# Moving half of a coupling update from GpSimd to VectorE and two normalisations from VectorE to ScalarE

### What does this kernel compute?

```python
def _L0_ffn_ref(x, ...):                       # on the normalised x
    gf = _global_net(x.mean(axis=1, keepdims=True), ...)
    out = x
    for _ in range(3):
        tf = _coupling_net(out, ...)           # 256 -> 256 -> 128 -> 64 -> 1, sigmoid
        combined = 0.7 * gf + 0.3 * tf
        coupling = 0.1 + adaptive_range * (combined - 0.5) * 2.0
        out = out + coupling * _twist(out)
    return out

x = x + jnp.tanh(g_xattn[0]) * _L0_xattn_ref(_layernorm(x), ctx_1024, ...)
x = x + jnp.tanh(g_ffn[0]) * _L0_ffn_ref(_layernorm(x), ...)
x = x + jnp.tanh(g_xattn[1]) * _L1_xattn_ref(ctx_1024, _layernorm(x), ...)   # 16 heads, 77 keys
x = x + jnp.tanh(g_ffn[1]) * _L1_ffn_ref(_layernorm(x), ...)                 # 8 experts, top 2
```

### What was edited?

VectorE does the first 256 columns of update 11, with `cs` (512 columns that are free by then) as its scratch, between the softmax subtractions of tiles 0 and 1; GpSimd does only the last 256 columns of update 11, and update 10 whole as before. The two row blocks of the last group that lie in the first half wait for VectorE's part instead of GpSimd's. The normalisations of tiles 2 and 3 of the second cross-attention leave VectorE: ScalarE does them, for which VectorE makes the shifts of the first group of tiles (`mean_shifts(5)`) where it only waited before. The wait of every later normalisation on ScalarE counts that one more set of shifts.

```diff
@@ -523,7 +523,7 @@
             def update(n):
 
                 g, c = ffn_group(n), tt[n % 2]
-                at = slice(G4 // 2 if n < 10 else 0, G4)
+                at = slice(0 if n == 10 else G4 // 2, G4)
                 x0, x1 = st_x[:, 0, g, at], st_x[:, 1, g, at]
                 if n < 10:
                     pool.wait_ge(q["f_a4"], n + 3)
@@ -532,7 +532,7 @@
                     pool.wait_ge(q["f_tanh"], n + 1)
                     pool.wait_ge(q["f_upd"], n + 4)
                     pool.wait_ge(q["f_half"], 2)
-                    seq(nc.gpsimd.tensor_scalar(c, c, cpl[:, 0:1], cpl[:, n - 9:n - 8], ALU.mult, ALU.add))
+                    seq(nc.gpsimd.tensor_scalar(c[:, at], c[:, at], cpl[:, 0:1], cpl[:, n - 9:n - 8], ALU.mult, ALU.add))
                 nc.gpsimd.tensor_tensor(u0[:, at], c[:, at], x1, ALU.mult).then_inc(q["f_prod"], 1)
                 nc.gpsimd.tensor_tensor(u1[:, at], c[:, at], x0, ALU.mult).then_inc(q["f_prod"], 1)
                 pool.wait_ge(q["f_prod"], 2 * (n - 7))
@@ -869,7 +869,10 @@
             def to_row(n, j, bank):
 
                 g = ffn_group(n)
-                pe.wait_ge(q["f_upd"], 2 * NG + n + 5)
+                if n == 3 and j < 2:
+                    pe.wait_ge(q["f_half"], 3)
+                else:
+                    pe.wait_ge(q["f_upd"], 2 * NG + n + 5)
                 for m in range(KD):
                     last = tr(ps[:, bank, P * m:P * m + P], st_x[:, m, g, P * j:P * j + P])
                 last.then_inc(q["f_bt"], 1)
@@ -1678,7 +1681,7 @@
             def columns_norm(i, k):
 
                 tile = tile_of(i, k)
-                act.wait_ge(q["a_shift"], 2 * i + k - 3)
+                act.wait_ge(q["a_shift"], 2 * i + k + 1)
                 if isinstance(tile, int):
                     act.wait_ge(q["a_xn"], 2 * i + k)
                 at = slice(tile, tile + 1) if isinstance(tile, int) else bass.ds(tile, 1)
@@ -1692,8 +1695,9 @@
             ev_columns(0, 1, a=False)
             nc.scalar.activation(gw[:, 2:3], mhalf[:, 0:1], ACT.Exp)
             ev_q(0, 1)
+            columns_norm(0, 2)
             exps(0, 0, "a", HD ** -0.5)
-            step1(0, 1, p2=False, xn1=False)
+            step1(0, 1, p2=False)
             step1(1, 0)
             step1(1, 1)
             step1(2, 0)
@@ -2146,14 +2150,20 @@
             def update_half(n):
 
                 g, b = ffn_group(n), n % 2
-                dve.wait_ge(q["f_a4"], 9 + b)
-                at = slice(0, G4 // 2)
-                x0, x1 = st_x[:, 0, g, at], st_x[:, 1, g, at]
-                seq.mark(v.tensor_tensor(u0[:, at], tt[b][:, at], x1, ALU.mult))
-                seq(v.tensor_tensor(u1[:, at], tt[b][:, at], x0, ALU.mult))
-                v.tensor_tensor(x0, x0, u0[:, at], ALU.add)
-                v.tensor_tensor(x1, x1, u1[:, at], ALU.subtract).then_inc(q["f_half"], 1)
-                dve.wait_ge(q["f_half"], b + 1)
+                at, half = slice(0, G4 // 2), slice(G4 // 2, G4)
+                x0, x1, c = st_x[:, 0, g, at], st_x[:, 1, g, at], tt[b][:, at]
+                if n < 10:
+                    dve.wait_ge(q["f_a4"], 9 + b)
+                    d0, d1 = u0[:, at], u1[:, at]
+                else:
+                    dve.wait_ge(q["f_tanh"], n + 1)
+                    d0, d1 = cs[:, at], cs[:, half]
+                    seq(v.tensor_scalar(c, c, cpl[:, 0:1], cpl[:, n - 9:n - 8], ALU.mult, ALU.add))
+                seq.mark(v.tensor_tensor(d0, c, x1, ALU.mult))
+                seq(v.tensor_tensor(d1, c, x0, ALU.mult))
+                v.tensor_tensor(x0, x0, d0, ALU.add)
+                v.tensor_tensor(x1, x1, d1, ALU.subtract).then_inc(q["f_half"], 1)
+                dve.wait_ge(q["f_half"], min(n - 7, 3))
 
             def ffn_out(n, u, bank, turn):
 
@@ -2179,7 +2189,7 @@
             ffn_out(1, 0, 1, 2)
             variances(5)
             ffn_out(0, 1, 4, 3)
-            dve.wait_ge(q["rstd_done"], 6)
+            mean_shifts(5)
 
 
             def ffn_row(n, j, bank, turn):
@@ -2227,11 +2237,10 @@
             ffn_out(1, 1, 4, 4)
             variances(6)
             soft(0, 0, "a")
-            xn0(0, 2, "a")
+            update_half(11)
             soft(0, 1, "a")
             dve.wait_ge(q["a_exp"], 1)
             v.tensor_reduce(den[:], sc[0].rearrange("p (h t) -> p h t", h=H), AX.X, ALU.add).then_inc(q["a_den"], 1)
-            xn0(0, 3, "a")
             mean_shifts(6)
 
             def between(i, k, norms):
```

### Where does the old version spend its time?

One profiled execution on the slowest core, in us unless ns is written; L12 is line 12 of the kernel. 1 busy time (PEld: TensorE's weight loads), 2 busy tenths in 40 slices (PEclk: granted clock), 3 DMA queues, 4 the chain that ended last, 5 costly groups with the idle time before them and its releaser, 6 DMA issues. The chain is left out here.

```text
span 682.0 us, 12362 instructions
## 1 busy us (share of the span) xinstructions
PE 656.8 (96%) x4078; PEld 445.1 (65%) x4079; DVE 391.9 (57%) x980; ACT 307.5 (45%) x581; POOL 192.2 (28%) x216
## 2 busy tenths in 40 slices
PE   8999999999999999889999799999999999999994
PEld 7777677777674433477877545656555777777773
DVE  4788877878833633889988549222343444444431
ACT  3454345345345556567777532011343444444530
POOL 3100000000000000696676201663023233333334
PEclk9999999999999999999999799999999999999998
DMA  9771000000016000000084200332563676767653
GB/s 293 207 231 47 0 1 0 0 0 0 1 39 209 0 1 9 1 2 3 2 320 177 91 1 16 118 118 85 164 170 51 168 180 178 177 177 177 154 117 38
DMA packets 54109, 63.50 MB, mean 93 GB/s; under 512 B 11394, under 2 KB 38100, under 8 KB 54066
## 3 DMA queue, kind: packets, MB, share of 16 engines
q1 hardware_dynamic: 46146, 52.68, 23.8%
q0 software_dynamic: 7920, 10.27, 8.9%
HBM read 46.12 MB, written 16.65 MB: 92 GB/s over the span
## 5 line engine op out<-in xcount | busy, mean ns | idle before, releaser
L623 PE MATMUL ps<-middle,work 128*128 128x256 f32 (+5 forms) x856 | 173.4, 411 | 1.2 <-ACT work L1398 0.8
L623 PEld LDWEIGHTS ps<-middle,work 128*128 128x128 f32 (+1 forms) x856 | 113.0, 163 | 49.2 <-issue 30.2
L1398 ACT ACTIVATE work<-ps 128x512 f32<-128x512 f32 (+3 forms) x189 | 79.8, 461 | 141.7 <-PE ps L626 130.9
L581 POOL DMA_INDIRECT out_rows<-masks x43 | 67.4, 1568 | 141.9 <-DMA out_rows<-masks 56.7
L623 PE MATMUL ps<-work,late 128*32 128x128 f32 (+2 forms) x928 | 101.2, 315 | 0.0
L623 PEld LDWEIGHTS ps<-work,late 128*32 128x32 f32 (+1 forms) x928 | 82.9, 148 | 20.8 <-issue 12.5
L626 PE MATMUL ps<-consts_sb,work 128*128 128x128 f32 (+1 forms) x520 | 75.6, 275 | 2.9 <-DVE work L1890 2.5
L623 PE MATMUL ps<-early,late 128*128 128x512 f32 (+2 forms) x192 | 77.8, 608 | 0.3 <-ACT early L1548 0.3
L623 PE MATMUL ps<-late,work 32*128 32x154 f32 (+2 forms) x528 | 75.8, 396 | 1.1 <-DVE work L2206 1.0
L626 PEld LDWEIGHTS ps<-consts_sb,work 128*128 128x128 f32 (+1 forms) x520 | 60.7, 140 | 19.1 <-issue 12.5
L520 POOL TENSOR_TENSOR rstd<-var_eps,minus_half 128x4 f32<-128x4 f32 (+1 forms) x11 | 14.3, 1304 | 200.5 <-DVE var_eps L1902 200.4
(11 more groups left out here) (256 smaller groups left out, 904.1 us busy)
## 6 DMA issues: line engine op xcount, KB each, us to landing
late<-in_w SPq DMA_DIRECT2D x36, 512.0 KB, 4.4
early<-in_w SPq DMA_DIRECT2D x16, 512.0 KB, 10.8
expert_rows<-work SPq DMA_DIRECT2D x34, 130.0 KB, 2.5
work<-expert_rows SPq DMA_DIRECT2D x34, 130.0 KB, 3.0
middle<-in_w SPq DMA_DIRECT2D x8, 512.0 KB, 7.7
out_rows<-x_rows SPq DMA_DIRECT2D x4, 512.0 KB, 3.0
x_rows<-in_x SPq DMA_DIRECT2D x2, 768.0 KB, 10.7
late<-in_ws SPq DMA_DIRECT2D x3, 512.0 KB, 4.0
```

Source lines behind the costliest of these rows:

```text
L581: pool.indirect_dma_start(out[:, :], bass.IndirectOffsetOnAxis(ap=index, axis=0), rows, None, compute_op=ALU.add).then_inc(q["e_add"], 16)
L623: return nc.tensor.matmul(o, l, r, start=start, stop=stop, **kw)
L1398: return nc.scalar.activation(o, i, ACT.Copy)
```

### How long did it take before?

| what | value |
|---|---|
| median of 3 executions | 682.02 us (681.75 to 685.6) |
| profiled execution, its own time | 683.79 us |
| its span | 682.0 us |
| TensorE busy | 656.8 us (96%) |
| VectorE busy | 391.9 us (57%) |
| ScalarE busy | 307.5 us (45%) |
| GpSimd busy | 192.2 us (28%) |
| chain that ended last, share of TensorE | 44% |

### Faster or slower?

The kernel now needs 0.74% more time.

The kernel with the change takes 686.92 us (median of 11 executions, 684.52 to 693.53) against 682.04 us (11 executions, 681.55 to 685.6): ratio 1.0074, 95% interval 1.0053 to 1.0095, that is 3.6 to 6.5 us slower. The profiled execution after took 686.61 us (span 684.7 us).

What follows compares the result with a forecast made beforehand. The prediction took VectorE, then once GpSimd, to pace about 13 us around the last two coupling updates, TensorE afterwards. Its terms, 5.4 - 2.84 = 2.5 us more, without a clock fall, gave 684.5 us, between 681.5 and 688.0.

Steps and rivals of the forecast that it cites:

- What bounds the part: Around the last two coupling updates, about 13 us: VectorE paces the steps, GpSimd once by 1.06 us, then TensorE.
- What the change takes off the path: Two normalisations on VectorE, 1.38 and 0.40 us, and tile 1's reciprocal's 1.06 us wait for GpSimd: 2.84 us off.
- The price of the five operations: Ahead of tile 1's subtraction, VectorE taking turns with GpSimd: 1.4, about 1.3, then three of 0.9 us, 5.4 us.
- VectorE's part of the sum: Five operations less what leaves the path, 5.4 - 2.84 = 2.5 us more, less if the engines overlap better.
- the clock as a side case: TensorE's idle time before tile 2's scores grows to some 2.5 us; if its clock falls, 2 to 3 us more.

### Why the direction was right and the loss about twice the forecast

**The main cause.** VectorE got five operations of 256 columns ahead of the subtraction of tile 1, and that subtraction was on the path. They took 4.69 us, as they took turns with GpSimd's operations, and TensorE then stood idle long enough for its clock to fall to 1.2 GHz. With the five taken out of the changed kernel, which leaves out their part of the update, it took 680.45 us, 0.9974 (0.9956 to 0.9993) of the time before; with them 686.92 us. Measured between tile 0's first score and tile 1's reciprocal, 17.29 us before and 21.02 us after, the account is this: without the five operations the change takes 15.67 us; with them, and with the clock held at 2.4 GHz by five idle matmuls, 19.31 us; the fall of the clock is the remaining 1.71 us.

**What bounds the part: right.** The prediction had VectorE pacing the first steps and GpSimd one step later, by a wait of 1.06 us at tile 1's reciprocal. In the trace after that wait is gone, and the five operations move TensorE's next scores behind VectorE.

**What the change takes off the path: right as a sum, not item by item.** It counted two normalisations (1.38 and 0.40 us) and the wait (1.06 us), 2.84 us. Against the 4.69 us of the five operations this leaves 1.85 us, and 2.02 us were measured with the clock held. But the items are not gains by themselves. With the two normalisations moved and nothing else the stretch was 17.30 us and the time 682.68 us (ratio 1.0003), because VectorE then waits 0.93 us for TensorE's scores and GpSimd still sets the reciprocal. With all three items but without the five operations the gain was 1.62 us. And with the five operations on VectorE and the two normalisations left there as well, the subtraction began only 0.23 us later than in the changed kernel: the normalisation then had 1.37 us beside GpSimd, and the five operations took 3.63 us instead of 4.69 us.

**The price of the five operations: mechanism right, size a little high.** The prediction said that the two engines take turns and put 5.4 us on the five. They took 4.69 us: 1.38 and 1.44 us for the first two, each to just behind the end of one of GpSimd's operations of 1.27 us, then 0.41, 0.58 and 0.95 us, where it had 0.9 us for each. With GpSimd's update 10 cut to one column they took 2.94 us; the stretch was then 18.96 us, with the clock at 0.50 for a while, so their place ahead of the subtraction costs time besides their price. VectorE's part of the sum was +2.5 us by forecast and 19.31 - 17.29 = +2.02 us by measurement. The Trainium skill, "SBUF — State Buffer", section "Who interferes with whom", says that a VectorE instruction with two inputs in SBUF contends with a GpSimd instruction that reads SBUF, and that reductions of VectorE never do. This case's traces agree: VectorE's products and sums of 256 columns went from 0.42 us to as much as 0.95 and 1.44 us beside GpSimd's operations, or an operation of GpSimd became longer in their place (0.80 us instead of 0.55 us), while the sum of tile 0's exponentials, a reduction of a tile in SBUF, took 1.43 us both beside a busy GpSimd (before) and with GpSimd idle (after).

**The step that failed: the clock as a side case.** The prediction foresaw the wait on TensorE (some 2.5 us; measured 1.78 and 1.21 us), pointed at the fall of the clock after a gap of 2.10 us at the attention's end, and estimated 2 to 3 us for it. But it kept this out of the sum and left 684.5 us as the likeliest time, 2.5 us above before, where 4.9 us were measured. The clock did fall, to 0.50 from 298 to 302 us in the trace. With five matmuls in the wait it stayed at 1.00 and the time was 684.13 us, close to the forecast that had no fall in it. The term was 21.02 - 19.31 = 1.71 us in the traces, below the estimate, and 686.92 - 684.13 = 2.79 us by the medians of executions timed on two occasions, within it. It belonged in the likeliest case.

**What is not accounted for.** The traces show 3.73 us in this part; the medians differ by 4.9 us, with an interval of 3.6 to 6.5 us. The difference of some 1.2 us lies inside the interval. The trace before is of an execution that took longer than the median, 683.79 us against 682.04 us, with a mean granted clock of 0.991, where the executions of that kernel timed beside the later runs have a median clock of 0.993 (23 of them) and 0.994 (29); the trace after, at 686.61 us and 0.986, is typical (11 executions, median clock 0.986). So the pair of traces may show less than the medians do, by a fall of the clock elsewhere: at the attention's end the clock was at half for some 7 us in both, but for some 3.5 us in the traces with five idle matmuls and without the five operations. That this is the 1.2 us is not shown.

**What stays open.** With GpSimd's update 10 cut down the clock fell as well, so the gain from ending the turns was not measured with the clock held. Whether VectorE's half would pay at another place in its order was not tried.

### What carries over to other kernels?

Before work is moved to another engine, look at what that engine does next and who waits for it: here a saving on GpSimd was real, 1.62 us, and was lost because its price stood in front of the subtraction on the path. Price elementwise work on VectorE by rows in which GpSimd is busy too, not by rows in which VectorE works alone. And when a sum lengthens a wait of TensorE, look in the same trace for places where the clock fell, and at all the gaps around them, not at the longest alone: here a wait of 1.78 us with one of 1.21 us close behind it was enough, each shorter than the gap of 2.10 us at the attention's end that the forecast went by. Then put the fall into the sum.

### What did the runs show of the hardware?

The clock fell without one long gap, and each time within the second of two. In the changed kernel TensorE stood idle for 1.78 us, worked for 0.31 us and stood idle for 1.21 us; the granted clock is still 1.00 at the end of the first gap and 0.50 from 296.80 to 297.39 us, before the second ends. With update 10 cut down the gaps were 1.21 and 0.87 us with 1.21 us of matmuls between them, and the clock went in the second (0.73 from 297.50 to 297.93 us). At the attention's end, in the kernel before, they were 2.15 and 0.78 us with 1.06 us of matmuls between them, and it went in the second too (0.63 from 382.10 to 382.90 us). The length of the longest gap does not tell these from others: with the normalisations alone moved a gap of 1.33 us at 302.6 to 303.9 us passed at 1.00.

Five matmuls, which filled 1.56 and 1.13 us of the two waits, were enough to hold the clock. Matmuls put in for this must also end before the wait does: eleven held it just as well and made the stretch 1.10 us longer than five.

Beside GpSimd the columns of a VectorE operation do not tell its time. An operation of 4 columns, 0.15 us in the changed kernel, took 1.25 us when it began 0.16 us behind the start of a GpSimd operation of 1.39 us. GpSimd pays too: the first operation of its half of update 11 took 0.55 us without VectorE's half beside it and 0.80 us in the changed kernel.
